# The softmax maximum as three bfloat16 parts, in an attention and MX feed-forward kernel

## The edit

The float32 maximum is formed as before (columns 0 to 3 of each block of 32). Its negative, converted to bfloat16, is written into the upper half of the float32 columns 4 to 7; the sum of the two is the remainder (columns 8 to 11); the same is done once more (columns 12 to 15), and the last remainder stands in columns 16 to 19. Each float32 column whose upper half is one part is read as bfloat16 by the turn. The parts in columns 4 to 7 and 12 to 15 have the opposite sign, and the selection matrix `picks` has -1 and +1 for them. The turn, its copy and the subtraction's operands are bfloat16.

```diff
         minusb = sb("minusb", [P, P], BF16)
         future_s, future_t, masked_t = (
             hT[:, TILES - SPARE - 3 + i, :].rearrange("p (j c) -> p j c", j=HG) for i in range(3))
-        pick = sb("pick", [P, GROUPS], F32)
-        picks = sb("picks", [P, GROUPS, P], F32)
+        places = sb("places", [P, PLACES], F32)
+        pick = sb("pick", [P, 2, GROUPS], F32)
+        picks = sb("picks", [P, GROUPS, P], BF16)
         tops = sb("tops", [P, 2, HG, GROUPS, 2], F32)
         minus_half = sb("minus_half", [P, 2], F32)
 
...
         kT = sb("kT", [P, 2, GROUPS, P], F32)
         pT = sb("pT", [P, HALVES, 2, GROUPS, P], F32)
         nmax = sb("nmax", [P, 2, HG, HD], F32)
-        nT = sb("nT", [P, P], F32)
+        nT = sb("nT", [P, P], BF16)
         rsum = sb("rsum", [P, 2, HO], F32)
         attn = sb("attn", [P, D], F32)
         h = sb("h", [P, 2, D], F32)
...
             def turn_maxima(n):
                 pe.wait_ge(nmax_ready, n + 1)
                 pe.wait_ge(k_copied, min(n + 2, TILES))
-                nc.tensor.transpose(turn[:, 0:P], nmax[:, n % 2, :, :].rearrange("p r c -> p (r c)"),
-                                    ident[:, :]).then_inc(n_turned, 1)
+                upper = nmax[:, n % 2, :, :].rearrange("p r c -> p (r c)").bitcast(BF16)
+                nc.tensor.transpose(turn[:, 0:P // 2].bitcast(BF16),
+                                    upper.rearrange("p (c t) -> p c t", t=2)[:, :, 1],
+                                    identb[:, :]).then_inc(n_turned, 1)
 
             def mask_turned(n):
                 for eye, mask in ((minusb, future_t), (hundredb, masked_t)):
...
                                  ).then_inc(identb_ready, 1)
             nc.scalar.activation(minusb[:, :], ident[:, :], ACT.Copy, scale=-1.0
                                  ).then_inc(identb_ready, 1)
-            act.wait_ge(pick_ready, 1)
-            nc.scalar.activation(picks[:, :, :], pick[:, :].unsqueeze(2).to_broadcast([P, GROUPS, P]),
+            act.wait_ge(pick_ready, 3)
+            nc.scalar.activation(picks[:, :, :], pick[:, 1, :].unsqueeze(2).to_broadcast([P, GROUPS, P]),
                                  ACT.Copy).then_inc(picks_ready, 1)
 
             def normalise(n):
...
             def copy_maxima(n):
                 act.wait_ge(n_turned, n + 1)
                 wait(act, st_done, n)
-                nc.scalar.activation(nT[:, :], turn[:, 0:P], ACT.Copy).then_inc(n_copied, 1)
+                nc.scalar.activation(nT[:, :], turn[:, 0:P // 2].bitcast(BF16), ACT.Copy).then_inc(n_copied, 1)
 
             def exponentials(n):
                 act.wait_ge(st_done, n + 1)
...
         @block.vector
         def _(dve):
             dve.wait_ge(ident_in, 16)
-            nc.vector.tensor_reduce(pick[:, :],
-                                    ident[:, :].rearrange("p (r c) -> p c r", c=HD)[:, 0:GROUPS, :],
+            nc.vector.tensor_reduce(places[:, :],
+                                    ident[:, :].rearrange("p (r c) -> p c r", c=HD)[:, 0:PLACES, :],
                                     AX, ALU.add).then_inc(pick_ready, 1)
+            dve.wait_ge(pick_ready, 1)
+            place = places[:, :].rearrange("p (s g) -> p s g", g=GROUPS)
+            nc.vector.tensor_tensor(pick[:, 0, :], place[:, 4, :], place[:, 1, :], ALU.subtract
+                                    ).then_inc(pick_ready, 1)
+            dve.wait_ge(pick_ready, 2)
+            nc.vector.tensor_tensor(pick[:, 1, :], pick[:, 0, :], place[:, 3, :], ALU.subtract
+                                    ).then_inc(pick_ready, 1)
 
             def statistics(n):
                 dve.wait_ge(x_in[n % AHEAD], (n // AHEAD + 1) * 16)
...
                 wait(dve, n_turned, n - 1)
                 dve.wait_ge(max_ready, n * 2 + 2)
                 nc.vector.tensor_reduce(nmax[:, u, :, 0:GROUPS], tops[:, u, :, :, :], AX, ALU.min
+                                        ).then_inc(split_steps, 1)
+                nc.vector.tensor_reduce(upper_half(u, 1), tops[:, u, :, :, :], AX, ALU.min, negate=True
+                                        ).then_inc(split_steps, 1)
+
+            def upper_half(u, s):
+
+                half = nmax[:, u, :, s * GROUPS:(s + 1) * GROUPS].bitcast(BF16)
+                return half.rearrange("p r (g t) -> p r g t", t=2)[:, :, :, 1]
+
+            def pairs(u, s):
+
+                both = nmax[:, u, :, s * GROUPS:(s + 2) * GROUPS]
+                return both.rearrange("p r (t g) -> p r g t", t=2)
+
+            def split_maxima(n):
+                u = n % 2
+                dve.wait_ge(split_steps, n * 4 + 2)
+                nc.vector.tensor_reduce(nmax[:, u, :, 2 * GROUPS:3 * GROUPS], pairs(u, 0), AX, ALU.add
+                                        ).then_inc(split_steps, 1)
+                dve.wait_ge(split_steps, n * 4 + 3)
+                rest = nmax[:, u, :, 2 * GROUPS:3 * GROUPS].unsqueeze(3)
+                nc.vector.tensor_reduce(upper_half(u, 3), rest, AX, ALU.min, negate=True
+                                        ).then_inc(split_steps, 1)
+                dve.wait_ge(split_steps, n * 4 + 4)
+                nc.vector.tensor_reduce(nmax[:, u, :, 4 * GROUPS:5 * GROUPS], pairs(u, 2), AX, ALU.add
                                         ).then_inc(nmax_ready, 1)
 
             def reciprocals(n):
...
                                         ).then_inc(wq_ready, 1)
 
             steps([(OUT, reciprocals), (OUT, weigh_outputs), 
-                   (SHIFT2, shifts2), (SCORE, maxima), (SCORE, limit_maxima),
+                   (SHIFT2, shifts2), (SCORE, maxima), (SCORE, limit_maxima), (SCORE, split_maxima),
                    (W_MAXIMA, weight_maxima), (W_FACTORS, weight_factors), (W_CLAMP, clamp_weights), (W_CLAMP, scale_weights),
                    (OUT, statistics2), (STATS, statistics), (OUT, mean_and_variance2),
                    (STATS, mean_and_variance), (HIDDEN, hidden_maxima), (SCALE_H, clamp_hidden),
```

More of the change, by code:

```diff
@@ L99 @@
 HALVES = 3
+PLACES = 20
 SPARE = 6
@@ L248, in attention_phase @@
         nmax_ready = sem("nmax_ready")
+        split_steps = sem("split_steps")
         st_done = sem("st_done")
```

## The program it belongs to

```python
# x, ctx: (32, 128, 512) float32; 16 heads of 32; causal mask
x = x + mha(layernorm(x), ctx, ctx)      # softmax over masked scores, q k^T / sqrt(32)
h = q_act(layernorm(x))                  # MX quantization in blocks of 32
gate, up = h @ q_w(w_gate).T, h @ q_w(w_up).T          # 2048 each
x = x + q_act(silu(gate) * up) @ q_w(w_down).T
```

## Where the time went without the edit

| | |
|---|---|
| time, median of 3 runs | 774.39 us (772.65 to 778.58) |
| profiled execution: its time, its span | 774.21 us, 772.4 us |
| busy share of the span: TensorE, VectorE, ScalarE, GpSimd | 91%, 80%, 69%, 57% |
| attention, 200 to 250 us: the same, busy us of 50 | 45.3, 44.1, 34.4, 40.2 |
| granted TensorE clock there | 0.95 |

### One profiled run, no edit

How to read it: one execution, slowest core, us unless ns; L and a number is a source line. 1 busy time by engine, 2 the same in 40 slices (tenths; PEclk the granted TensorE clock), 3 DMA queues, 4 the chain that set the end, 5 groups by cost and what they waited for, 6 DMA issues and landing times. The chain is left out here.

```text
span 772.4 us, 22781 instructions
## 1 busy us (share of the span) xinstructions
PE 703.7 (91%) x8759; PEld 481.7 (62%) x8800; DVE 616.1 (80%) x1425; ACT 532.6 (69%) x886; POOL 443.7 (57%) x456
## 2 busy tenths in 40 slices
PE   1899999998999999999649999999999999999996
PEld 0789888887888888888524444444444444444442
DVE  2587888898988888898557888888888888888886
ACT  2455566676666776766477777777778777778775
POOL 6277877777797777778734444444444444444442
PEclk9999999999999999999659999999999999999999
DMA  6122222332223231201000000000000000000001
GB/s 180 62 83 81 98 83 84 99 98 78 67 80 95 74 106 62 70 22 52 2 1 0 28 15 28 28 28 16 28 29 14 29 28 28 15 28 28 15 28 42
DMA packets 20989, 39.28 MB, mean 51 GB/s; under 512 B 2321, under 2 KB 2449, under 8 KB 20881
## 3 DMA queue, kind: packets, MB, share of 16 engines
q1 hardware_dynamic: 20880, 37.82, 15.0%
HBM read 29.43 MB, written 8.39 MB: 49 GB/s over the span
## 5 line engine op out<-in xcount | busy, mean ns | idle before, releaser
L961 POOL TENSOR_TENSOR fz<-inter,finv 128x512 fp8e4<-128x512 f32 x128 | 151.1, 1181 | 216.1 <-DVE finv L1010 216.1
L943 ACT ACTIVATE fzb<-fz 128x512 bf16<-128x512 fp8e4 x128 | 144.1, 1126 | 0.0
L975 DVE TENSOR_TENSOR inter<-sg,u_ps 128x512 f32<-128x512 f32 x128 | 88.0, 687 | 57.3 <-ACT sg L930 50.2
L899 PE MATMUL g_ps<-gateT,hT 128*128 128x512 bf16 x497 | 130.9, 383 | 2.3 <-PEq L165 1.3
L917 PE MATMUL y_ps<-downT,iT 128*128 128x512 bf16 x499 | 130.7, 381 | 0.7
L899 PE MATMUL u_ps<-upT,hT 128*128 128x512 bf16 x499 | 130.5, 381 | 0.7
L950 ACT ACTIVATE iT<-t_ps 128x512 bf16<-128x512 bf16 x128 | 76.4, 597 | 78.7 <-PE t_ps L907 78.7
L428 PE MATMUL o_ps<-vals,pT 128*128 128x33 f32 x1024 | 126.3, 279 | 2.1 <-issue 1.9
L428 PEld LDWEIGHTS o_ps<-vals,pT 128*128 128x128 f32 x1024 | 122.2, 196 | 7.0 <-issue 3.1
L689 DVE TENSOR_REDUCE tops<-s_ps 128x8 f32<-128x1024 f32 x64 | 75.3, 1218 | 25.8 <-PE s_ps L381 25.7
L647 POOL TENSOR_TENSOR wy<-wM,wy 128x512 f32<-128x512 bf16 x48 | 54.5, 1163 | 67.8 <-DVE wM L810 67.8
(11 more groups left out here) (89 smaller groups left out, 1185.3 us busy)
## 6 DMA issues: line engine op xcount, KB each, us to landing
x<-x_dram SPq DMA_DIRECT2D x32, 256.0 KB, 2.7
ctx<-ctx_dram SPq DMA_DIRECT2D x32, 256.0 KB, 3.0
out_dram<-y SPq DMA_DIRECT2D x32, 256.0 KB, 2.0
wraw<-w_gate_dram SPq DMA_DIRECT2D x16, 256.0 KB, 3.6
wraw<-w_up_dram SPq DMA_DIRECT2D x16, 256.0 KB, 3.9
wraw<-w_down_dram SPq DMA_DIRECT2D x16, 256.0 KB, 4.5
ident<-identity_dram SPq DMA_DIRECT2D x1, 64.0 KB, 2.0
```

Source lines behind the costliest of these rows:

```text
L899: mm = nc.tensor.matmul(to[:, s, :], hT[:, tile, k * P:(k + 1) * P], w[:, k, cols], start=(k == 0), stop=(k == NK - 1))
L943: nc.scalar.activation(blocks_last(zb[:, s, :]), z8[:, c % 3, :].rearrange("p (b j) -> p j b", b=NB), ACT.Copy).then_inc(zb_ready, 1)
L961: nc.gpsimd.tensor_tensor(z8[:, c % 3, :].rearrange("p (b j) -> p b j", b=NB), inter[:, s, :].rearrange("p (b j) -> p b j", b=NB), inv[:, ...
L975: nc.vector.tensor_tensor(inter[:, s, :], sg[:, s, :], u_ps[:, s, :], ALU.mult).then_inc(inter_ready, 1)
```

## Measured

Change in run time: +2.7%.

The kernel after takes 796.57 us, the median of 4 runs (791.58 to 799.20), where the kernel before takes 774.48 (4 runs by then): a ratio of 1.0269, 95% interval 1.0214 to 1.0324. The change costs some 22 us; 785 us were forecast.

What follows compares the result with a forecast made beforehand. A VectorE and GpSimd loop, once per two tiles, was taken as the bound. The split adds 0.85 us per pair, 13.6 us, lowered to 11; the subtraction's saving stays hidden: 785 us, range 773 to 791.

Steps and rivals of the forecast that it cites:

- a loop of VectorE, GpSimd and VectorE again: Attention stage while weights are prepared: VectorE and GpSimd work repeating once per two tiles, about 22.2 us, sets the pace.
- What the operations cost: Four added small VectorE operations per tile: three dependent at 0.24 us, one at about 0.1, so 0.85 us per tile.
- only one tile per pair counts: VectorE and GpSimd loop: holds one tile's split per pair, so 0.85 us more per pair, 13.6 us over 16 pairs.
- 0.7 us per pair, 11 us in all: Net loss taken for the attention stage, lowered from 0.85 us per pair where the way on VectorE alone leads.
- the other way round, on VectorE alone: Odd maxima to even maxima on VectorE: gains 0.85 us of operations, loses 0.77 of subtraction, about nothing.
- What the subtraction saves: TensorE's subtraction goes from 1.17 us in float32 to 0.40 in bfloat16, 0.77 us per tile, outside the loop.
- TensorE should not see them: Added operations do not delay TensorE: parts ready about 1 us after the maxima, turned scores take 1.5 us.
- the sum: Loop gets one split and none of the subtraction's saving: 13.6 us over 16 pairs, lowered to 11 us.
- 25 us if its chain were the bound: Rival: TensorE's chain binds, saving up to 25 us over 32 tiles; half gives about 766 us; faster by over 1%: 0.07.

Runs made afterwards that it cites:

- bfloat16 alone: Kernel after with one bfloat16 part per maximum, no remainders, as many VectorE operations as the kernel before: 780.76 us, 1.0077; with 20 idle products in TensorE's wait, 776.94 us, 1.0016.

## Review

### Why the prediction was wrong

The main cause of the measured outcome, 22 us slower by the medians and 21 by the ratio of 1.0269, is in two parts. Some 11 us are the four small VectorE operations on the maxima of every second tile, 0.76 us per pair of tiles, which stand in a loop of VectorE and GpSimd work that sets the pace. Put alone into the float32 kernel these operations give a ratio of 1.0172 on the tiles of odd index, 1.0168 on all tiles and 1.0015 on those of even index. The rest goes with TensorE's clock: TensorE was given less to do and waited longer, its next scores ran at half clock, and these are in the loop. With its wait filled by idle products the whole change costs 1.0180 in place of 1.0269, so some 7 us are the clock's; the two intervals overlap a little, but the steady pairs say the same (23.60 us each after, 23.06 with the filling). The ratio of 1.017 of the operations alone is 13 us, and some of these go with the clock too: the kernel with them on odd tiles has two pairs of 26 us, each behind a pair at a granted clock of 0.74 or 0.75, where its steady pairs take 23.

Point by point:

- What bounds the kernel: that a loop of VectorE, GpSimd and VectorE again, once per pair of tiles, sets the pace, was right. GpSimd's piece stayed 8.04 us, and both VectorE pieces together went from 14.24 to 15.75 us.
- What the operations cost: 0.85 us per tile was forecast, 0.76 measured (0.86 us from the first of the five operations to what follows them, 0.10 before): the 0.24 us from start to start was read off operations on 48 elements, and here it is 0.21. That only one tile per pair counts was right: on odd tiles alone they cost as much as on all. The 0.85 was then lowered to 0.7 us per pair, 11 us in all, for the pairs in which the other way round, on VectorE alone, leads. Measured, it is 0.72 us per pair over eleven pairs with TensorE's wait filled, so this term was about right; the operations alone cost 13 us, with what the clock adds to them. The Trainium skill's page "VectorE: DVE Perf Modes", in the section on the TRN2 errata, says that operations reading SBUF pay a fixed extra latency per instruction, not a factor, so that many small tiles pay it each time. The trace agrees: operations on 16 and on 32 elements per partition take 0.17 and 0.19 us, one on 48 takes 0.20.
- What the subtraction saves: 0.77 us per tile on TensorE was exact (1.17 to 0.40 us), and that it lies beside the loop was right: bfloat16 alone, with its wait filled, runs at 1.0016 of the kernel before.
- The step that failed is "TensorE should not see them", and with it the sum, in which TensorE's waits count for nothing. It was checked for one wait only, that of the turn of the maxima, which is indeed not delayed (parts ready at 195.42 us, turn at 196.40). But the weights, which TensorE turns once per pair, come from the same loop: TensorE's wait for them, from 40 to 340 us, went from 3.8 us in 7 places to 27.5 us in 13, a part because VectorE is later (7.6 us with the operations alone) and a part because TensorE is done sooner (13.9 us with the shorter subtraction alone). In such a wait of 2.53 us the granted clock fell from 1.00 to 0.55; after it the clock was at the lower of its two levels (1.2 in place of 2.4 GHz), and the next scores take 2.03 us where they take 1.11 at the full clock. They end later than VectorE is ready for them: the maxima wait 0.66 us, and VectorE's piece from the scaling of the weights to the maxima goes from 6.83 to 7.57 us. That is a term the sum lacks. Against a quick pair of the kernel before it is 0.74 us, as large as the split's own 0.76; against the mean of the pairs before, some of which had slow scores already, it is less: 11 steady pairs take 22.34 us each before, 23.60 after and 23.06 with TensorE's wait filled, so 0.72 us per pair for the split and 0.54 for the clock. Over 15 pairs these are 10.8 and 8.1 us; in the sum there were 0.7 and nothing.
- The saving on TensorE had two values in the forecast, 25 us if its chain were the bound, or hidden. It had a third, a loss: with bfloat16 alone TensorE waited longer, its clock from 100 to 340 us was 0.87 in place of 0.96, and the kernel was slower, 1.0077 (1.0040 to 1.0114).

The Trainium skill's page "TensorE: Matmul & The Clock Gate", in the section "What's actually happening", tells that the throttled clock is the default and that recent activity of the engine releases it. The trace agrees: products of the identity with itself, whose result nobody reads, brought the scores from 2.03 back to 1.11 us and the clock from 0.86 to 0.96. The term could have been foreseen from rows of the profile before: already there, scores took 2.02 us in some pairs, shortly after a wait of TensorE for the weights (0.65 us), and the maxima waited 0.46 us for them.

What stays open: the second phase starts 21.84 us later than before. Of these, 0.36 us arise ahead of the first pair, 4.55 in the first three pairs, 13.83 in the eleven steady ones and 3.10 behind them. In the first three and behind the steady ones the clock was lower as well (0.79 in the second pair, and 0.73 in the last, which took 23.02 us where it took 21.54 at 1.00), but no run separates clock and operations there. With the filling the first three pairs were longer still, 72.5 us against 68.3 after and 63.8 before, with a clock of 0.75 in the first; why it fell there was not tried. These rows are of one execution of each kernel.

### What to carry to other kernels

Before an engine beside the critical loop is given less work, look at what it does with the time: if it is TensorE and it waits inside the loop, a shorter product can lower its clock, and the work behind the wait is paid at half speed. Search the profile before the change for the same row at two lengths (1.11 and 2.02 us here); that the slow form occurs in some pairs already shows how near it is. And count small operations by where they stand: the same four cost some 13 us in one half of the tiles and nothing measurable in the other.

### What the hardware did that was not expected

- Making TensorE's work shorter by 0.77 us per tile slowed the kernel by 0.8%. Twenty idle products per pair (32 of them took 1.95 us) took that back: 1.0077 and 1.0016.
- A wait of 1.64 us for the weights (one part alone) or 2.53 us (kernel after), behind TensorE's short pieces of work, was followed by scores at half clock; with the wait broken into 1.95 us of work and 1.38 us of waiting the clock held.
- A chain of dependent small VectorE reductions goes at 0.21 us per operation (194.59, 194.80, 195.02, 195.23 us), two independent ones at 0.11.
- A long stretch at half clock was followed by a far longer pair. In the float32 kernel with the operations on odd tiles, 16 products that take 1.87 to 1.97 us took 3.46 at half clock, and the next pair took 26.66 us where steady ones take 23.05.
- VectorE's scaling of the weights (128x1536) takes 1.39 us when it starts beside a GpSimd operation and 0.55 when it starts 0.88 us later or more, about as that ends; up to there the next operation starts at the same time either way. VectorE can come some 0.85 us late for nothing.
